# Second attention on ScalarE: the copy of the turned maxima moved ahead of the normalisation, the gate's best eight behind the spread of the keys

## The edit

In ScalarE's body for the second attention (`body_with_spreads`) two calls move. No operation is added, dropped or resized.

```diff
                         if on(-3):
                             expert_rows(old)
+                        if on(0):
+                            maxima_copied(i)
                         if on(2):
                             normalise(ex)
+                        if on(1):
+                            spread(nx, Kbd, Kt, "kbd")
                         if on(-4):
                             keep_top(i.at(-4))
-                        if on(0):
-                            maxima_copied(i)
-                        if on(1):
-                            spread(nx, Kbd, Kt, "kbd")
                         if on(-3):
                             rows_copied(old)
```

## The program it belongs to

```python
x = x + _L0_xattn_ref(_layernorm(x), ctx, ctx, mask, ...)
x = x + _L0_ffn_ref(_layernorm(x), ...)          # 32 experts, best 4
x = x + _L1_xattn_ref(_layernorm(x), ctx, ctx, ...)
x = x + _L1_ffn_ref(_layernorm(x), ...)          # 8 experts, best 2

def _L1_xattn_ref(query, key, value, Wq, bq, Wk, bk, Wv, bv, Wo, bo):
    ...
    Q = Q * cos + _rotate_half(Q) * sin
    K = K * cos + _rotate_half(K) * sin
    scores = jnp.einsum('bhtd,bhsd->bhts', Q, K) / jnp.sqrt(jnp.asarray(hd, Q.dtype))
    attn = jax.nn.softmax(scores, axis=-1)
    context = jnp.einsum('bhts,bhsd->bhtd', attn, V)
    context = context.transpose(0, 2, 1, 3).reshape(B, T, D)
    return context @ Wo + bo
```

## Baseline

| | |
|---|---|
| median of 3 runs | 1723.83 us (1717.18 to 1724.66) |
| the profiled execution | 1721.61 us, its span 1719.8 us |
| copies of the turned maxima in the second attention | 32, between 884.4 and 1248.9 us |
| busy share of the whole span | PE 79%, DVE 69%, POOL 64%, ACT 56% |

### Profiler output for the unedited kernel

One profiled execution on the slowest core, in us unless ns is written; L12 is line 12 of the kernel. 1 busy time (PEld: TensorE's weight loads), 2 busy tenths in 40 slices (PEclk: granted clock), 3 DMA queues, 4 the chain that ended last, 5 costly groups with the idle time before them and its releaser, 6 DMA issues. The chain is left out here.

```text
span 1719.8 us, 56129 instructions
## 1 busy us (share of the span) xinstructions
PE 1353.2 (79%) x19662; PEld 1035.4 (60%) x19663; DVE 1180.5 (69%) x3530; ACT 961.4 (56%) x2450; POOL 1096.4 (64%) x1338
## 2 busy tenths in 40 slices
PE   5899999739677777777358888888844999998784
PEld 3677677514376767767236666666622787776563
DVE  5788888689577777777348989998867222222175
ACT  2678778527455555555147877877826444444342
POOL 3677777500477777777477777777110777777773
PEclk9999999869899999999669999999965999999987
DMA  4311111000144443434224222222000222222184
GB/s 139 108 46 42 41 45 42 24 7 1 28 108 106 106 108 102 110 104 111 59 56 165 70 61 70 70 66 66 27 13 6 55 55 54 54 55 55 52 238 133
DMA packets 128803, 122.84 MB, mean 71 GB/s; under 512 B 27676, under 2 KB 113724, under 8 KB 127932
## 3 DMA queue, kind: packets, MB, share of 16 engines
q0 software_dynamic: 26624, 56.35, 12.8%
q1 hardware_dynamic: 101886, 64.47, 12.5%
q10 hardware_dynamic: 192, 0.67, 0.1%
HBM read 80.24 MB, written 41.18 MB: 71 GB/s over the span
## 5 line engine op out<-in xcount | busy, mean ns | idle before, releaser
L1577 POOL DMA_INDIRECT arena<-expert_rows,token_of_slot x432 | 416.6, 964 | 282.6 <-issue 221.4
L428 POOL DMA_INDIRECT arena<-slot_results,slot x256 | 253.3, 990 | 99.4 <-issue 76.3
L1968 DVE TENSOR_TENSOR arena<-bank,arena 128x352 f32<-128x352 f32 x144 | 75.5, 524 | 223.5 <-ACT arena L1947 223.4
L1901 PE MATMUL bank<-W,arena 128*128 x576 | 196.9, 465 | 0.9 <-ACT arena L1959 0.9
L1812 POOL DMA_INDIRECT token_results<-arena,slot x144 | 141.7, 984 | 53.3 <-issue 44.1
L454 POOL TENSOR_TENSOR arena<-arena,fixed 128x1024 f32<-128x1024 f32 x64 | 122.7, 1918 | 46.1 <-ACT arena L758 43.8
L1675 PE MATMUL bank<-arena 128*128 128x128 f32 x1152 | 146.2, 282 | 0.0
L750 ACT ACTIVATE arena<-bank 128x512 f32<-128x512 f32 x256 | 131.8, 602 | 21.9 <-PE bank L986 21.9
L1675 PEld LDWEIGHTS bank<-arena 128*128 128x128 f32 x1152 | 139.6, 198 | 0.2
L1915 PEld LDWEIGHTS bank<-W,arena 128*128 128x128 f32 (+1 forms) x864 | 115.1, 191 | 37.9 <-issue 30.5
L1620 PE MATMUL bank<-fixed,arena 128*128 128x128 f32 x288 | 48.5, 292 | 101.9 <-DMA arena<-expert_rows,token_of_slot 101.9
(11 more groups left out here) (229 smaller groups left out, 3394.6 us busy)
## 6 DMA issues: line engine op xcount, KB each, us to landing
slot_results<-arena SPq DMA_DIRECT2D x72, 256.0 KB, 2.4
arena<-in_ctx_t SPq DMA_DIRECT2D x64, 128.0 KB
expert_rows<-arena SPq DMA_DIRECT2D x64, 128.0 KB
arena<-token_results SPq DMA_DIRECT2D x32, 256.0 KB, 3.6
arena<-expert_rows,token_of_slot POOLq DMA_INDIRECT x432, 2.5
W<-in_w SPq DMA_DIRECT2D x4, 1032.0 KB
X<-in_x SPq DMA_DIRECT2D x32, 128.0 KB, 2.1
arena<-slot_results,slot POOLq DMA_INDIRECT x256
```

The costliest lines, as they stand in the source:

```text
L428: nc.gpsimd.indirect_dma_start(out=gb[i.par][:, to:to + D], out_offset=None, in_=ys, in_offset=bass.IndirectOffsetOnAxis(ap=slot[:, at, k: ...
L1577: nc.gpsimd.indirect_dma_start(out=XE[n % R][:, c * ROW:(c + 1) * ROW], out_offset=None, in_=ts, in_offset=bass.IndirectOffsetOnAxis(ap=to ...
L1901: last = nc.tensor.matmul(H_[2 * r + u][:, 0:F1], XT[i.par][:, c * P:(c + 1) * P], W1a[:, bass.ds(x_e, 1), u * F1:(u + 1) * F1], start=Tru ...
```

## Expected

The prediction took VectorE to set the pace in the second attention. A gate delay of +1.6 us less about 1.5 us regained when GpSimd is late summed to near zero, giving 1724 us, between 1716 and 1732.

## Measured

The kernel needs nearly the same time, 0.30% more.

The kernel after took 1729.05 us (median of 18 runs, 1724.6 to 1732.86) against 1724.24 us before (18 runs, 1717.18 to 1727.96): a ratio of 1.0030, 95% interval 1.0019 to 1.0040. It is slower by 0.3%, 4.8 us between the medians, inside the stated range and inside the half per cent that was called the same. The profiled execution took 1725.57 us, its span 1723.8 us. Both profiled executions, before (1721.61 us) and after, are about 3 us faster than the medians of their kernels, so the traces show where time went, and the medians how much.

The account below looks back on a forecast made before the run.

Parts of the forecast that it names:

- the half per cent that was called the same: Whole kernel: time within 0.5% of the kernel before, chance 0.75; faster by over 0.5% had 0.10, slower 0.15.
- VectorE sets the pace, with rounds of about 11.4 us: Second attention: VectorE busy 42.24 us of a 46 us stretch, one loop round about 11.4 us.
- The spread of the keys doesn't start earlier, since it waits for VectorE's sum: ScalarE, second attention: VectorE's sum ends at 1052.40 us and the spread starts at 1052.43, so no earlier start.
- All that follows on ScalarE comes 0.3 us later, which eats the slack of the logits and costs up to 3 us: Rows copied feed the gate: 0.3 us delay against 0.24 us slack leaves 0 to 0.1 us a round.
- TensorE's last matmuls of the turned scores come about 0.4 us earlier: Second attention: maxima copied near 1050.7 instead of 1051.77 us, letting these matmuls start about 0.4 us earlier.
- the sum: Whole kernel: 32 x 0.05 = +1.6 us of delay less about 1.5 us regained, near zero.
- A microsecond or two comes back in the rounds in which GpSimd is late: Few rounds with GpSimd late by up to 4.2 us: the copy no longer queues behind it, regaining 1 or 2 us.
- The stated way to a slower kernel, the gate's delay reaching VectorE in full: Gate in second attention: 0.3 us x 30 rounds = 9 us, time 1733 us; slower by over 0.5% had chance 0.15.
- the two terms that were added: Second attention: +1.6 us from the gate's delay over 32 rounds, less about 1.5 us from rounds with GpSimd late.

## Looking back

### Why the prediction was right in its range and missed the cause

**The main cause.** The change made the kernel slower by 0.3% (1729.05 against 1724.24 us, interval 1.0019 to 1.0040) because TensorE's clock now falls again and again in the second attention. Before, TensorE waited for ScalarE in short pieces, 5.1 us for the copied maxima and 2.0 us for the copied rows in ten rounds, at most 0.6 us each. After, it waits in one piece a round, ahead of the gate's matmuls, 10.5 us in all and 0.88 to 1.24 us each. Behind the longer of these waits, in every second of these rounds, the granted clock fell from 1.00 to 0.50, the 32 matmuls of the scores took 2.01 us instead of 1.12 and the 64 of the values 1.65 instead of 1.10. The rotary projections behind them came late, and VectorE, which sets the pace, waited about 0.5 us for them. Ten rounds took 119.49 us instead of 116.24. With the change kept and the idle time filled with repeated matmuls the clock stayed at 1.00, ten rounds took 116.31 us and the kernel 1721.08 us, ratio 0.9975 to the kernel before. So without the fall of the clock the change costs nothing: that is shown. That the gathering of the waits brings the fall is argued from the traces, and length isn't all that counts: the trace before has a round in which TensorE waited 2.57 us in one piece at a clock of 1.00. Nor does the clock alone settle the size of the loss. With only the copy of the maxima moved, the whole-program clock was as low as with the full change (0.910 to 0.917 against 0.911 to 0.919, the kernel before 0.919 to 0.929), and the kernel took 1.8 us more instead of 4.8.

The Trainium skill, "TensorE: Matmul & The Clock Gate", section "A second HAM failure mode: psum-queue depth-cycling", tells of a kernel whose TensorE idles briefly between groups of matmuls often enough that the clock swings between half and full rate. The trace agrees: the granted clock swings between 0.50 and 1.00, and the piece without work that comes before a fall is 1.21 us.

Step by step:

- *VectorE sets the pace, with rounds of about 11.4 us.* The pace is right, the length is not: between the first and the last of 32 copies lie 31 rounds, so a round is 364.5 / 31 = 11.76 us on average. The forecast doesn't rest on it. In ten rounds before it waited for no other engine, and with TensorE at the full clock the rounds took about 11.8 and 11.4 us in turn, with the best eight alone moved as with both moves.
- *The spread of the keys doesn't start earlier, since it waits for VectorE's sum.* Right: after the change ScalarE is idle for 0.52 us behind the normalisation and starts the spread at the end of that sum. The early copy of the maxima bought nothing.
- *All that follows on ScalarE comes 0.3 us later, which eats the slack of the logits and costs up to 3 us.* The lateness is there, the cost is not. In ten rounds after, VectorE never waited for the logits. With the best eight alone behind the keys' spread the kernel took 1724.43 us, ratio 0.9993 (0.9981 to 1.0005).
- *TensorE's last matmuls of the turned scores come about 0.4 us earlier.* Right: the waits of 0.4 to 0.6 us ahead of them are gone. But this is where the forecast stopped looking. It counted the earlier start as harmless because TensorE isn't the pace. TensorE then reaches the gate earlier and the gate's rows come later, so the idle time there grows from at most 0.4 us to between 0.9 and 1.2. The failed step is the sum: it had no term for TensorE's clock and so took the durations of TensorE's work as unchanged, while the 32 matmuls of the scores went from 1.12 us to 2.01 in every second round.
- *A microsecond or two comes back in the rounds in which GpSimd is late.* It can't be seen in the times. GpSimd's longest delay of ScalarE, 4.2 us, is also less than it looks: the usual wait is 2.3. With both orders run at nearly the full clock, through repeated matmuls of 0.45 us a round (order of before) and 0.89 us (new order), the ratios to the kernel before were 0.9970 (0.9958 to 0.9981) and 0.9975 (0.9964 to 0.9987): no worth of the order shows either way.
- *The time.* 1724 us was forecast, 1729.05 measured, within 1716 to 1732. The stated way to a slower kernel, the gate's delay reaching VectorE in full, was not the one that made it slower. That the number came out in the range is partly luck: neither of the two terms that were added showed up, and the one that made the loss wasn't in the sum.

Each move alone was level within its interval: 1.0009 (0.9997 to 1.0021) for the copy of the maxima, 0.9993 (0.9981 to 1.0005) for the best eight. The first lets the clock fall all through the stage (0.92 in one stretch), the second only in some stretches. The trace of the copy alone shows more loss (121.71 us for ten rounds) than its times do; part of that is that the profiled execution before was itself 3 us faster than its kernel's median. How the two moves make up the 0.3% stays open.

### What to carry to other kernels

When a move on another engine shortens one wait of TensorE and lengthens another, add up its idle time by piece, not only by round, and look at the granted clock in windows of a microsecond: with several waits of up to 0.6 us the clock stayed at 1.00 here, behind one of 1.2 us it fell to 0.50 and lengthened matmuls that lay well behind the wait. An engine with slack is not safe to starve. The test costs one line: repeat matmuls that write the same result in the gap. If the granted clock rises and the kernel gets faster with more work, the clock was part of the cost. Run the same filling in the kernel before too: here it gained as much there, and only both together tell what the change itself is worth.

### What was not expected of the hardware

- More TensorE work made the kernel faster: in the order of before, 0.45 us of repeated matmuls a round gave a ratio of 0.9970 (0.9958 to 0.9981). The profiled execution before held the full clock through most of this stage; the whole-program clock of its other executions, 0.915 to 0.927 beside a filled 0.926 to 0.932, suggests that they lose part of it. There is no trace of those executions.
- The same wait doesn't always bring a fall. With the best eight alone moved, two rounds with a wait of 0.85 and 0.83 us ahead of the gate had the scores behind it done in 1.12 us, and the next such round, again with 0.85 us, in 2.01. The length of the wait alone doesn't say when the clock falls. The strongest case is a round in which GpSimd is late and TensorE waits for the copy of the maxima. Before, it waited 2.57 us in one piece, the clock stayed at 1.00 and the scores behind the gate took 1.12 us. In the order of before with the repeated matmuls, the same wait, 2.54 us in the round at the same place, was followed by a clock of 0.50, and that round and the next took 3.3 us longer than their like before. The rows before, and then with the repeated matmuls, there with the window of 1 us in which the clock is 0.50:

```profile
1006.31 1.12 PE L986 MATMUL bank<-arena,fixed 32*64 32x256 f32 x32 [2.57 <-ACT arena L851]
1010.43 1.12 PE L943 MATMUL bank<-arena 32*64 32x256 f32 x32 [0.17 <-issue]
```

```profile
1006.45 2.01 PE L986 MATMUL bank<-arena,fixed 32*64 32x256 f32 x32 [2.54 <-ACT arena L851]
1008.00:1009.00 1.00, 1.00 (x16) 0.61 (x4) 0.00 (x0) 0.00 (x0) 0.70 (x2) 0.50 0.03 8
```
